# Attention weights: dividing behind the value product, and five of eight tiles turned by VectorE blocks and DMA instead of TensorE

**Profiler page.** One profiled execution on the slowest core, in us unless ns is written; L12 is line 12 of the kernel. 1 busy time (PEld: TensorE's weight loads), 2 busy tenths in 40 slices (PEclk: granted clock), 3 DMA queues, 4 the chain that ended last, 5 costly groups with the idle time before them and its releaser, 6 DMA issues.

```text
span 402.1 us, 6805 instructions
## 1 busy us (share of the span) xinstructions
PE 384.7 (96%) x2237; PEld 316.9 (79%) x2237; DVE 287.2 (71%) x555; ACT 242.4 (60%) x446; POOL 207.7 (52%) x151
## 2 busy tenths in 40 slices
PE   4969999999999999999999999999999999989996
PEld 2547688888888888888888888888888766679996
DVE  3769788869895989598868968885977434206564
ACT  1468667747774777566765756774776247464440
POOL 0076737825781587267636744682575131057560
PEclk9999999999999999999999999999999999999999
DMA  4910230010001001000100010001001335026786
GB/s 112 360 57 2 92 145 0 2 52 0 0 10 42 0 0 52 0 0 0 52 0 0 0 52 0 0 0 54 2 0 27 104 91 115 2 52 158 198 220 210
DMA packets 7647, 22.76 MB, mean 57 GB/s; under 512 B 1808, under 2 KB 2576, under 8 KB 7408
## 3 DMA queue, kind: packets, MB, share of 16 engines
q0 software_dynamic: 1952, 9.13, 9.7%
q1 hardware_dynamic: 4384, 12.77, 8.9%
q10 hardware_dynamic: 1296, 0.66, 0.6%
HBM read 14.17 MB, written 4.19 MB: 46 GB/s over the span
## 4 chain that ended last, share of the span: by engine, by line
PE 75%; DVE 9%; ACT 8%; issue 5%; DMA 1%; POOL 1%; DVEq 0%; ACTq 0%
PE PS L400 58%; PE PS L480 9%; PE PS L538 5%; ACT E L877 3%; PE PS L525 2%; DVE ETL L1176 2%; DVE NMX L1161 1%; ACT ETH L886 1%; DVE XTF L1125 1%; DVE HNL L1188 1%; DMA MISC<-in_misc 1%; ACT HNH L860 1%; DVE T L1198 1%; DVE GS L1094 0%; ACT E L908 0%
## 5 line engine op out<-in xcount | busy, mean ns | idle before, releaser
L1476 POOL TENSOR_TENSOR E<-E,RI 128x1024 f32<-128x1024 f32 x64 | 124.7, 1948 | 104.6 <-DVE RI L1166 104.6
L877 ACT ACTIVATE E<-PS,NMX 128x1024 f32<-128x1024 f32 x64 | 71.5, 1118 | 43.4 <-DVE NMX L1161 43.3
L886 ACT ACTIVATE ETH<-PS 128x512 fp32r<-128x512 f32 x128 | 69.6, 597 | 35.3 <-PE PS L480 34.9
L1161 DVE TENSOR_REDUCE NMX<-PS 128x1 f32<-128x1024 f32 x64 | 77.9, 1217 | 14.6 <-PE PS L400 14.5
L1176 DVE TENSOR_TENSOR ETL<-PS,ETH 128x512 fp32r<-128x512 f32 x128 | 82.0, 682 | 4.6 <-ACT ETH L886 3.8
L480 PE MATMUL PS<-MISC,E 128*128 128x128 f32 x512 | 67.4, 274 | 3.7 <-POOL E L1476 2.7
L480 PEld LDWEIGHTS PS<-MISC,E 128*128 128x128 f32 x512 | 58.7, 140 | 15.0 <-POOL E L1476 5.9
L400 PE MATMUL PS<-ETH,VH 128*128 128x512 f32 x128 | 54.2, 423 | 0.2 <-DVE ETL L1176 0.2
L400 PE MATMUL PS<-ETH,VL 128*128 128x512 f32 x128 | 50.3, 393 | 0.0
L400 PE MATMUL PS<-ETL,VH 128*128 128x512 f32 x128 | 50.0, 391 | 0.0
L400 PE MATMUL PS<-KH,QH 128*128 128x512 f32 x128 | 41.5, 405 | 1.7 <-ACT E L877 1.2
(11 more groups left out here) (187 smaller groups left out, 705.8 us busy)
## 6 DMA issues: line engine op xcount, KB each, us to landing
XTF<-in_xt SPq DMA_DIRECT2D x8, 512.0 KB, 3.3
GX<-X POOLq DMA_DIRECT2D x8, 512.0 KB, 4.6
X<-in_x SPq DMA_DIRECT2D x7, 512.0 KB, 8.0
out<-X SPq DMA_DIRECT2D x7, 512.0 KB, 4.7
ETH<-in_synh POOLq DMA_DIRECT2D x1, 1024.0 KB, 5.1
ETH<-in_gam POOLq DMA_DIRECT2D x1, 900.4 KB, 9.2
ANH<-in_anah POOLq DMA_DIRECT2D x1, 896.0 KB, 5.1
ANL<-in_anal POOLq DMA_DIRECT2D x1, 896.0 KB, 6.8
```

What stands on the lines that cost most here:

```text
L877: act.activation(E[:, (t % 4) * N:(t % 4 + 1) * N], s_bank(t), ACT.Exp, bias=NMX[:, t % 2:t % 2 + 1], accum_out=RS[:, t % 4:t % 4 + 1]).th ...
L886: act.activation(et[:, h, 4 * k:4 * k + 4, i * P:(i + 1) * P], bank(ET_BANK + k).rearrange("p (j n) -> p j n", j=4), ACT.Copy).then_inc(s[ ...
L1161: dve.tensor_reduce(NMX[:, t % 2:t % 2 + 1], s_bank(t), AX.X, ALU.max, negate=True)\
L1476: TT(e, e, RI[:, t % 4:t % 4 + 1].broadcast_to([P, N]), ALU.mult)\
```

**Starting point.**

- time, median of 3 runs: 403.87 us (403.68 to 403.97)
- span of the profiled execution, its own time: 402.1 us
- TensorE (PE) busy: 384.7 us, 96%
- VectorE (DVE) busy: 287.2 us, 71%
- ScalarE (ACT) busy: 242.4 us, 60%
- GpSimd (POOL) busy: 207.7 us, 52%
- granted TensorE clock, mean: 1.000

**Task.**

```python
hn = group_norm(x) * norm_w + norm_b
q, k, v = (conv1x1(hn, w, b).reshape(b, c, n) for w, b in ...)   # n = 1024
att = jnp.einsum('bci,bcj->bij', q, k) * c ** (-0.5)
att = jax.nn.softmax(att, axis=2)
out = jnp.einsum('bcj,bij->bci', v, att).reshape(b, c, h, w)
x = x + conv1x1(out, wp, bp)
# then: fft2, a 7x7 filter made from its centre, channel mixing, ifft2, + x
```

**Modification.** The exponentials are no longer divided. Instead, the output of the value product is multiplied by the reciprocal sums and by the group norm scale in one VectorE operation. For that, the reciprocals of a half image are block-transposed (VectorE, 32 x 32 blocks), stored to HBM and read back spread over all partitions into RB.

Tiles 0, 1 and 4, 5, 6 of an image (of the first image only 4, 5, 6, of the last only 0 and 1) are no longer turned by TensorE. VectorE transposes their 32 x 32 blocks in SBUF, one DMA stores the 512 KB tile to HBM and four DMAs read it back with the blocks in place. ScalarE then copies it to the high part and GpSimd subtracts for the low part. ETL is laid out anew, in runs of 32 elements, and the value product reads it with a stride. E has two tiles instead of four; the other two hold the tiles on their way out. The low part of the attention output moves from VectorE to GpSimd. The order of work in each engine's program is written out anew.

```diff
-            def scale(b, t):
-                pool.wait_ge(s["v_ri"], TILES * b + t + 1)
-                e = E[:, (t % 4) * N:(t % 4 + 1) * N]
-                TT(e, e, RI[:, t % 4:t % 4 + 1].broadcast_to([P, N]), ALU.mult)\
-                    .then_inc(s["g_scl"], 1)
...
+        FIRST_HALF, SECOND_HALF = (0, 1), (4, 5, 6)
+        def moved(b, t):
+            return (is_later(b) and t in FIRST_HALF) or (b_is_not_last(b) and t in SECOND_HALF)
...
+            def turn_blocks(b, t):
                 dve.wait_ge(s["a_exp"], TILES * b + t + 1)
...
+                dve.transpose(block_tile(t).rearrange("p (g j n) -> p j g n", g=4, j=TILES),
+                              e_tile(t).rearrange("p (j g n) -> p j g n", g=4, j=TILES))\
+                    .then_inc(s["v_tb"], 1)
...
+            def send(b, t):
+                sp.wait_ge(s["v_tb"], move(b, t) + 1)
+                sp.dma_start(away[MOVED.index(t)].rearrange("a j g n -> (a j) (g n)"),
+                             block_tile(t)).then_inc(d_sent[t], 16)
+
+            def fetch(b, t):
+                sp.wait_ge(d_sent[t], 16 * sent(b, t))
+                for g in range(4):
+                    sp.dma_start(raw_tile(t)[32 * g:32 * g + 32, :]
+                                 .rearrange("p (a n) -> p a n", a=4),
+                                 away[MOVED.index(t)][:, :, g].rearrange("a j n -> j a n"))\
+                        .then_inc(d_back[t], 16)
...
+            def moved_hi(b, t):
+                act.wait_ge(d_back[t], 64 * b + (64 if t in SECOND_HALF else 0))
+                act.activation(eth_rows(t), raw_rows(t), ACT.Copy).then_inc(s["a_hp"], 1)
...
+            def moved_lo(b, t):
+                pool.wait_ge(s["a_hp"], move(b, t) + 1)
+                low = ETL[:, t * N:(t + 1) * N].rearrange("p (s j n) -> p s j n", s=4, j=TILES)
+                TT(low, raw_rows(t), eth_rows(t).bitcast(F32), ALU.subtract)\
+                    .then_inc(s["g_lp"], 1)
...
+            def row_sums(b, h):
+                dve.wait_ge(s["a_exp"], TILES * b + 4 * h + 4)
...
+                dve.reciprocal(RI[:, 4 * h:4 * h + 4], RS[:, 4 * h:4 * h + 4])\
+                    .then_inc(s["v_rc"], 1)
+                dve.wait_ge(s["v_rc"], 2 * b + h + 1)
+                dve.transpose(RIT[:, h, :], RI[:]).then_inc(s["v_ri"], 1)
...
+            def send_sums(b, h):
+                sp.wait_ge(s["v_ri"], 2 * b + h + 1)
+                sp.dma_start(sums[h].rearrange("c g r -> g c r"), RIT[:, h, :])\
+                    .then_inc(d_ro[h], 16)
+
+            def fetch_sums(b, h):
+                sp.wait_ge(d_ro[h], 16 * b + 16)
+                sp.dma_start(RB[:, h * HALF:(h + 1) * HALF],
+                             sums[h, 4 * h:4 * h + 4].rearrange("(a t) g r -> a (t g r)", a=1)
+                             .broadcast_to([P, HALF]))\
+                    .then_inc(d_rb[h], 16)
...
+            def normalise(p, h, pv=PV_BANK):
 
                 d_ = slice(h * HALF, (h + 1) * HALF)
...
+                dve.wait_ge(s["p_pv"], 2 * p + h + 1)
+                dve.wait_ge(d_rb[h], 16 * p + 16)
+                dve.wait_ge(s["g_x1"], 2 * p + 1)
+                STT(out=T[:, d_], in0=bank(pv), scalar=GAO[:, 0:1], in1=RB[:, d_],
+                    op0=ALU.mult, op1=ALU.mult).then_inc(s["v_on"], 1)
...
+            def out_lo(p, h):
+                d_ = slice(h * HALF, (h + 1) * HALF)
+                pool.wait_ge(s["a_oh"], 2 * p + h + 1)
+                TT(HNL[:, d_], T[:, d_], HNH[:, d_].bitcast(F32), ALU.subtract)\
+                    .then_inc(s["g_ol"], 1)
...
             def exp(b, t):
                 act.wait_ge(s["v_mx"], TILES * b + t + 1)
...
+                    if moved(a, u):
+                        act.wait_ge(s["v_tb"], move(a, u) + 1)
+                    else:
+                        act.wait_ge(s["p_tr"], 2 * turn(a, u) + 2)
+                act.activation(e_tile(t), s_bank(t), ACT.Exp,
                                bias=NMX[:, t % 2:t % 2 + 1],
+                               accum_out=RS[:, t:t + 1]).then_inc(s["a_exp"], 1)
...
+            # ScalarE, start of an image
+                if prev and moved(p, 5):
+                    moved_hi(p, 5)
+                if cur:
+                    exp(b, 0)
...
+                if prev and moved(p, 6):
+                    moved_hi(p, 6)
+                if cur:
+                    exp(b, 1)
```

More of the change, by code:

```diff
@@ L246, in attention_filter_kernel @@
         GAO = sb("GAO", [P, 1])
[L247 to L251, removed]
+        CONST = sb("CONST", [P, 4])
+        MINUS_HALF, ONE, PLUS_HALF, UNUSED = (CONST[:, i:i + 1] for i in range(4))
+        NMX, RS, RI = sb("NMX", [P, 2]), sb("RS", [P, TILES]), sb("RI", [P, 32])
+        RIT, RB = sb("RIT", [P, 2, 32]), sb("RB", [P, N])
         W1, B1, W2 = sb("W1", [NK, HID]), sb("B1", [HID, 1]), sb("W2", [HID, 3])
@@ L323, in attention_filter_kernel @@
             p_gx a_gx p_rt a_rt p_r3 a_r3 p_v3 a_v3 v_gf p_vt a_vth v_vtl
+            v_tb a_hp g_lp
             a_kbh p_kh a_kh2 g_kx p_z v_o""".split()
         s = {n: sem(n) for n in names}
+        d_sent = {t: sem(f"d_sent{t}") for t in MOVED}
+        d_back = {t: sem(f"d_back{t}") for t in MOVED}
+        d_ro = [sem(f"d_ro{h}") for h in range(2)]
+        d_rb = [sem(f"d_rb{h}") for h in range(2)]
         d_kxx = [sem(f"d_kxx{n}") for n in range(B)]
+        away = nc.dram_tensor("away", (len(MOVED), 4, 32, 4, 2 * P), F32)
+        sums = nc.dram_tensor("sums", (2, 32, 4, 32), F32)
         block = ctx.enter_context(nc.Block())
@@ new lines, in image @@
+            def image(b, cur, prev, nxt):
+                p = b - 1
+                if prev and moved(p, 5):
+                    send(p, 5)
+                if prev and moved(p, 4):
+                    fetch(p, 4)
+                if prev and moved(p, 6):
+                    send(p, 6)
+                if prev:
+                    send_sums(p, 0)
+                    send_sums(p, 1)
+                if prev and moved(p, 5):
+                    fetch(p, 5)
+                if prev and moved(p, 6):
+                    fetch(p, 6)
+                if prev:
+                    fetch_sums(p, 0)
+                if cur and moved(b, 0):
+                    send(b, 0)
+                if cur and prev:
+                    tokens(b)
+                if cur and moved(b, 1):
+                    send(b, 1)
+                if prev:
+                    fetch_sums(p, 1)
+                if cur and moved(b, 0):
+                    fetch(b, 0)
+                if cur and moved(b, 1):
+                    fetch(b, 1)
+                if cur and moved(b, 4):
+                    send(b, 4)
@@ L382, in _ @@
+            attention(image, sp)
             sp.wait_ge(s["g_vl"], 2 * B)
@@ L444, in group_norm_bias, with project @@
                     .then_inc(s["p_bv"], 1)
[L446 to L457, removed]
+            def project(of, w, h, done, base):
+                if base == 0 and not is_later(of):
+                    pe.wait_ge(s["v_hl"], h + 1)
+                elif base == 0:
+                    pe.wait_ge(s["g_hl"], 2 * of + h - 1)
+                if is_later(of) and h == 0:
+                    pe.wait_ge(s["a_exp"], TILES * of - (1 if base == 0 else 0))
+                o = PS[:, base + h * HALF:base + (h + 1) * HALF]
+                for n, (a, r) in enumerate(passes(WH[:, w, :], WL[:, w, :],
+                                                  HNH[:, h * HALF:(h + 1) * HALF],
+                                                  HNL[:, h * HALF:(h + 1) * HALF])):
+                    ins = mm(o, a, r, n == 0, n == 2)
+                ins.then_inc(s[done], 1)
             def scores(b, t):
                 q0 = slice(t * P, (t + 1) * P)
+                if t >= 2:
+                    pe.wait_ge(s["a_exp"], TILES * b + t - 1)
                 for n, (a, r) in enumerate(passes(QH[:, q0], QL[:, q0], KH, KL)):
@@ L470, in scores, with transposes @@
                 ins.then_inc(s["p_s"], 1)
[L472 to L482, removed]
+            def transposes(b, t, k):
+                if k == 0:
+                    pe.wait_ge(s["a_exp"], TILES * b + t + 1)
+                if t == FIRST_TURNED and k == 0 and is_later(b):
+                    pe.wait_ge(s["v_ur"], 2 * b - 1)
+                if is_later(b) or t > 0:
+                    pe.wait_ge(s["v_lo"], 2 * turn(b, t) + k - 1)
+                for j in range(4):
+                    c0 = (4 * k + j) * P
+                    ins = pe.transpose(bank(ET_BANK + k)[:, j * P:(j + 1) * P],
+                                       e_tile(t)[:, c0:c0 + P], eye)
+                ins.then_inc(s["p_tr"], 1)
             def values(b, h, c, pv=PV_BANK):
                 if c == 0:
-                    pe.wait_ge(s["v_lo"], 16 * b + 8 * h + 8)
+                    pe.wait_ge(s["v_lo"], 2 * turn(b, 4 * h + 4))
+                    if moved(b, (FIRST_HALF or (8,))[0] if h == 0 else SECOND_HALF[0]):
```

(318 more changed lines are left out.)

353 lines of the change are left out of this document (183 added, 170 removed).

**Predicted.** The prediction took TensorE to bound the kernel, busy 38.03 of 38.10 us per loop image. Removing 30.4 us of transposes would give 373.5 us; about 10 us of new waits made it 383 us, range 374 to 396.

**Effect.** New time over old: 0.968, so faster.

The changed kernel takes 390.67 us (389.88 to 391.33) where the kernel before takes 403.77 us: a ratio of 0.968, 95% interval 0.966 to 0.969. It is 13.1 us faster, and the forecast was 20.9 us.

What follows compares the result with a forecast made beforehand.

Steps and rivals of the forecast that it cites:

- TensorE's time counts, and 35 tiles of transposes leave it: In the loop TensorE is the limit, so removed transposes count in full: 30.4 us in all, 4.35 per loop image.
- the 33.7 that TensorE's work allows: Loop image time in us with the carried tiles' transposes gone and no new waits, against 38.10 before.
- The other engines have room: In a loop image VectorE, ScalarE and GpSimd fit into about 33.7 us; VectorE stays near 30.5 us, 90% busy.
- The estimate for the block transpose: On VectorE, 1.2 us per carried tile, five per loop image, 6.0 us, judged by the row maximum over as many elements.
- VectorE's sum: Per loop image VectorE loses ten subtractions, 6.8 us, and gains five block transposes, 6.0 us, staying near 30.5 us.
- A store and a fetch, near 3.3 us each, hide behind 10 us of other work; 1.3 us of waits per image are left: Carried tiles' DMA hides behind other TensorE work; new TensorE waits, at image starts and behind VectorE's queue, total about 10 us.
- late landings as the way to end slower: Carried tiles land late, delaying exponentials in ScalarE's order: 5 us exposed per image, about 409 us; slower had chance 0.07.
- The sum: Whole kernel: 30.4 us of transposes leave, about 10 us of new waits come at 1.3 per image, giving 383 us.

**Why the prediction was right in direction and too high in size.**

**TensorE's time counts, and 35 tiles of transposes leave it.** Right. Eight transposes of 0.87 us for each of 35 carried tiles are 30.4 us; the changed kernel has 280 matmuls fewer, and when the fetches were made cheaper to issue, a loop image came down to 34.4 us, close to the 33.7 that TensorE's work allows; the last 0.7 us were not taken apart. This is the main cause of the 13.1 us gained: 30.4 us of TensorE's work went, and 17.3 came back as waits and at the ends. With tile 6 put back on TensorE the kernel took 397.57 us, 6.9 more than the changed one; its transposes in seven images are 6.1 of them by the 0.87, but the waits changed as well, so this run alone does not show it.

**The other engines have room.** Right. The estimate for the block transpose, 1.2 us by the row maximum, met 1.239 us measured; VectorE is busy for 30.5 us of a 36.0 us image (152.59 / 5), as forecast, and GpSimd for 21.2. VectorE's sum left out two subtractions of the attention output that leave it and two multiplications that come, some 0.75 us each; that they cancel was luck. The Trainium skill ("Vector Engine (DVE) Microarchitecture Reference", 3.8, the reshape front-end) says that a 32 x 32 transpose keeps up one element per cycle and lane; the trace agrees so far as the transpose of 1024 elements a lane costs what the row maximum over as many does (1.214 us).

**A store and a fetch, near 3.3 us each, hide behind 10 us of other work; 1.3 us of waits per image are left.** This step failed, in its sizes. The prediction named the place, ScalarE's copies of tiles 5 and 6 between the first exponentials, but what is given back is 2.3 us in each loop image. It had named late landings as the way to end slower, at 5 us an image; they came, at less than half of that. The round trip of tile 6 in the trace is 10.7 us from the end of its turning to the copy, not 6.6, and so as long as the work that was to hide it: 0.5 us behind other issues, 3.95 for the store to land, 2.2 for the first three of four fetch issues, 3.92 for the last fetch to land. Of the 4.1 us on top, 2.7 are issues and about 1.3 slower landings. The prediction counted landing times, and not that a fetch is four DMAs, issued one after the other, 0.43 us each at the median and up to 1.28, on one queue that also carries the stores, tokens and sums: 20 fetch issues, some 10 us of a 36 us image with the short waits between them.

**Main cause of the missing gain.** The time to issue the fetches on SyncE's single queue. With one DMA of 512 KB per tile in place of four of 128 KB, the same bytes in the same 1 KB rows (but the blocks not put in their places), the kernel took 381.98 us instead of 390.67, and a loop image 34.4 us instead of 36.0: 1.6 of the 2.3 us that were given back. With three DMAs of 2 KB each put ahead of every such fetch, so that the number of issues was four again and the bytes nearly the same, it took 393.94 us and 36.3 us. The large fetch landed 4.3 us after its issue in both, so neither the amount of data nor the width of a transfer explains the difference. Fetching tiles 5 and 6 in the middle of the image from other data, with as many issues, gave 384.67 us; ScalarE then still waited for tile 0, 1.1 to 1.9 us an image. With one DMA per tile it waited for tile 0 in none of five loop images, so the queue delays the early tiles as well.

The Trainium skill ("DMA: Bandwidth & Descriptors", anatomy of one DMA) puts most of a transfer's fixed cost of about 2 us in completion and some 50 ns in the sequencer's dispatch, measured on GpSimd's path. That most of it is latency agrees with the runs: a fetch of 128 KB lands after 3.7 us and one of 512 KB after 4.3. A fetch's issue on SyncE's queue takes 0.43 us at the median in the changed kernel's trace, and that decides here.

**It was not the place of tile 6's copy in ScalarE's order.** With the copy put behind the second exponential the kernel took 391.87 us: TensorE then waited for GpSimd's subtraction of that tile instead, 8.1 us in five images. Other orders of work were not tried.

**The ends of the kernel.** The sum allowed the first and the last image 1.3 us of waits each, like the others; 4.1 us went. Up to the first exponential of image 1 the kernel gained 1.0 us where 16 transposes fewer would save 1.7. From the last image's first exponential on it got 0.8 us slower where 24 fewer would save 2.6. Of these 3.4 us, two new waits of TensorE account for 3.2: 2.1 us for GpSimd's low part of the attention output, and 1.1 us for the first exponentials, which stand behind the carried tiles of the image before. In the last image nothing is left to hide the longer chain behind the value product. The chain of waits of the changed kernel there (start, length, what):

```profile
300.21 0.75 DVE T L1461
...
300.98 0.64 ACT HNH L1041
...
301.69 1.27 POOL HNL L1808
...
303.01 2.36 PE PS L527 x9
...
308.65 0.76 DVE T L1461
...
309.43 0.64 ACT HNH L1041
...
310.15 1.26 POOL HNL L1808
...
311.46 0.96 PE PS L527 x3
```

Twice VectorE multiplies, ScalarE copies and GpSimd subtracts in a row (about 2.8 us) before TensorE projects; before the change ScalarE and VectorE did it in two steps of 0.695 and 0.747 us. This is read from the traces; no run changed it alone. What was lost ahead of image 1 was not taken apart.

**What stays open.** The price of the division alone: with all tiles turned by TensorE in the new order the kernel took 454.55 us. TensorE then waited 22.0 us in a stretch of 210 for PSUM banks to come free, in an order that is made for carried tiles, so this says nothing of the division.

**What to carry to other kernels.**

When work goes from an engine to DMA, add up the issues on the queue as well as the bytes: one tile in four DMAs cost its last quarter three more issues of about 0.45 us, and every later store and fetch on that queue stood behind them. Follow a carried tile from the instruction that makes it to the first one that reads it, with every issue and landing on the way, and compare that sum with the work that can stand in between, where its reader stands in its own engine's order. Putting the reader behind other work may only move the wait to the next engine, as it did here.

**What was not expected of the hardware.**

A DMA issue on SyncE's queue took a median of 0.43 us for 128 KB in 128 rows of 1 KB (140 issues, 0.30 to 1.28), and as much for 2 KB in 128 rows of 16 bytes (105 issues). For 512 KB in 512 rows of 1 KB it took 0.43 us behind the tiny ones and 0.38 without them. So the time to issue these fetches followed the number of DMAs, and neither their bytes nor their rows. And a fetch of a quarter of the bytes landed only 0.6 us sooner (3.7 against 4.3 us).
